# First attention of a hybrid block: the weighted sums of two key tiles in one block of matmuls

## The diff under test

The dictionary `WEIGHED`, which says behind which group which key tile is weighed, gives two key tiles to group 11 (tiles 0 and 1 of the pair whose scores are being formed) and two to group 3 (tiles 2 and 3 of the pair before it); groups 7 and 15 have none. `W` holds all four key tiles of a pair, TensorE waits once for both tiles of a block, and the exponentials of a key tile wait for the same tile of the pair before.

```diff
-    WEIGHED = {7: 0, 11: 1, 15: 2, 3: 3}
+    WEIGHED = {11: (0, 1), 3: (2, 3)}
...
-        W = sb("W", [P, 2, 2, 2, S])
+        W = sb("W", [P, KT, 2, 2, S])
...
             def weigh(p, s, kt):
-                pe.wait_ge(w_ready, UNITS * p + 8 * kt + 8)
                 if kt == 0:
                     pe.wait_ge(loaded_v, 16 * (p + 1))
                     need(pe, o_out, p)
...
-                            mm = nc.tensor.matmul(ps_o[g:g + VW, :], V[:, s, KT * a + kt, j, :], W[:, kt % 2, a, j, 512 * h:512 * h + 512],
+                            mm = nc.tensor.matmul(ps_o[g:g + VW, :], V[:, s, KT * a + kt, j, :], W[:, kt, a, j, 512 * h:512 * h + 512],
...
                     if g in WEIGHED:
-                        d = 4 if WEIGHED[g] == KT - 1 else 3
+                        d = 4 if KT - 1 in WEIGHED[g] else 3
                         if t.has(d):
-                            weigh(t.item(d), t.slot(d), WEIGHED[g])
+                            pe.wait_ge(w_ready, UNITS * t.item(d) + 8 * WEIGHED[g][1] + 8)
+                            for kt in WEIGHED[g]:
+                                weigh(t.item(d), t.slot(d), kt)
...
                         if u % 8 == 0:
-                            need(act, pv_done, KT * p + kt - 1)
+                            need(act, pv_done, KT * (p - 1) + kt + 1)
                         act.wait_ge(sc_ready, UNITS * p + u + 1)
-                        nc.scalar.activation(W[:, kt % 2, a, j, 512 * h:512 * h + 512], sc[:, u % BANKS, :], ACT.Exp).then_inc(w_ready, 1)
+                        nc.scalar.activation(W[:, kt, a, j, 512 * h:512 * h + 512], sc[:, u % BANKS, :], ACT.Exp).then_inc(w_ready, 1)
```

## The computation

```python
attn = jnp.einsum('bqc,bkc->bqk', q * SCALE, k)
rel_h = jnp.einsum('bhwc,hkc->bhwk', r_q, Rh)
rel_w = jnp.einsum('bhwc,wkc->bhwk', r_q, Rw)
attn = (attn.reshape(b * NUM_HEADS, h, w, h, w) + rel_h[:, :, :, :, None] + rel_w[:, :, :, None, :]).reshape(b * NUM_HEADS, n, n)
attn = jax.nn.softmax(attn, axis=-1)
out = jnp.einsum('bqk,bkc->bqc', attn, v)
```

## The kernel as it stood

| | before |
|---|---|
| time, median of 3 | 3699.14 us (3687.67 to 3707.84) |
| profiled execution: time, span | 3691.29 us, 3689.6 us |
| busy share of the span: TensorE, VectorE, ScalarE, GpSimd | 91%, 64%, 52%, 22% |
| maxima, L598 matmul, count and mean | 1536, 449 ns |
| reduction of a ring bank, L710 VectorE, count and mean | 1536, 681 ns |
| exponential of a unit, L672 ScalarE, count and mean | 1536, 609 ns |
| weighing, L624 matmul, count and busy in all | 3072, 366.7 us |
| VectorE idle before L710, until TensorE had filled a bank | 247.6 us |
| ScalarE idle before L672, until TensorE had scores | 489.1 us |

### Profiler output for the unedited kernel

The page is one execution under the profiler, slowest core; times in us unless marked ns, Lnnn a source line. Parts: engine busy times, 40 slices in busy tenths (PEclk is TensorE's granted clock), DMA queues, the critical chain, the costliest instruction groups (busy, mean ns, idle before and its releaser), DMA issues. The chain is left out here.

```text
span 3689.6 us, 80751 instructions
## 1 busy us (share of the span) xinstructions
PE 3341.2 (91%) x25348; PEld 2234.2 (61%) x25349; DVE 2363.7 (64%) x4776; ACT 1914.1 (52%) x4192; POOL 820.8 (22%) x668
## 2 busy tenths in 40 slices
PE   8969999999999999799789999999679999849994
PEld 4645555555555555477555555555368888738883
DVE  6748778878887888277677878777323333373333
ACT  4525666666666666444346666666433333214441
POOL 1021333323233332033300000000111111044441
PEclk9978999999999999899889999999889999859997
DMA  6873333333343332167522222222321111131115
GB/s 191 273 209 52 69 58 65 63 58 68 53 68 58 65 62 48 37 205 219 177 72 71 66 63 67 69 67 64 98 61 56 55 55 43 35 87 52 50 51 159
DMA packets 215477, 317.20 MB, mean 86 GB/s; under 512 B 41462, under 2 KB 159255, under 8 KB 210008
## 3 DMA queue, kind: packets, MB, share of 16 engines
q1 hardware_dynamic: 192934, 267.74, 28.6%
q0 software_dynamic: 13392, 33.12, 3.4%
q10 hardware_dynamic: 9048, 14.99, 1.4%
HBM read 184.92 MB, written 129.63 MB: 85 GB/s over the span
## 5 line engine op out<-in xcount | busy, mean ns | idle before, releaser
L710 DVE TENSOR_REDUCE a_Mh<-a_ring 128x1 f32<-128x512 f32 x1536 | 960.1, 681 | 247.8 <-PE a_ring L598 247.6
L672 ACT ACTIVATE a_W<-a_sc 128x512 f32<-128x512 f32 x1536 | 793.4, 609 | 489.3 <-PE a_sc L611 489.1
L598 PE MATMUL a_ring<-a_K,a_Qh 63*128 63x512 f32 x1536 | 628.5, 449 | 37.1 <-POOL a_Qh L554 33.5
L937 ACT ACTIVATE a_W<-a_sc 128x512 f32<-128x512 f32 (+3 forms) x1152 | 507.8, 492 | 284.6 <-PE a_sc L881 270.1
L977 DVE TENSOR_REDUCE a_Mh<-a_ring 128x1 f32<-128x512 f32 (+3 forms) x1152 | 566.8, 550 | 130.9 <-PE a_ring L864 95.7
L611 PE MATMUL a_sc<-a_Qh,a_K 64*128 64x512 f32 x1536 | 564.8, 418 | 5.4 <-DMA a_Qh<-a_Mt 1.8
L611 PE MATMUL a_sc<-a_Ql,a_K 64*128 64x512 f32 x1536 | 540.5, 401 | 0.0
L611 PE MATMUL a_sc<-a_Qh,a_E 64*128 64x512 f32 x1536 | 531.5, 395 | 0.0
L859 PE MATMUL a_ring<-a_K,a_A 48*128 48x512 f32 (+3 forms) x1152 | 434.6, 442 | 31.8 <-DMA a_K<-scratch_khi 26.9
L877 PE MATMUL a_sc<-a_A,a_K 49*128 49x512 f32 (+3 forms) x1152 | 401.4, 406 | 0.1
L611 PEld LDWEIGHTS a_sc<-a_Qh,a_K 64*128 64x128 f32 x1536 | 267.9, 186 | 218.3 <-issue 123.1
(11 more groups left out here) (254 smaller groups left out, 5675.2 us busy)
## 6 DMA issues: line engine op xcount, KB each, us to landing
a_X<-scratch_relw SPq DMA_DIRECT2D x96, 256.0 KB, 4.9
a_K<-scratch_khi SPq DMA_DIRECT2D x288, 64.0 KB, 2.5
a_V<-scratch_v SPq DMA_DIRECT2D x96, 136.0 KB, 2.9
scratch_relh<-n_relh SPq DMA_DIRECT2D x8, 1536.0 KB, 5.5
scratch_relw<-n_relw SPq DMA_DIRECT2D x8, 1536.0 KB, 9.5
a_X<-scratch_qT SPq DMA_DIRECT2D x96, 128.0 KB, 4.0
a_X<-scratch_relh SPq DMA_DIRECT2D x96, 128.0 KB, 4.1
scratch_ctx<-a_octx POOLq DMA_DIRECT2D x192, 64.0 KB, 2.4
```

Of the source, the lines that this page charges most:

```text
L598: nc.tensor.matmul(ring[:, b, :], Qh[rows, s, j, c * P:c * P + P], K[rows, s, j, :], start=True, stop=True).then_inc(max_ready, 1)
L672: nc.scalar.activation(W[:, kt % 2, a, j, 512 * h:512 * h + 512], sc[:, u % BANKS, :], ACT.Exp).then_inc(w_ready, 1)
L710: nc.vector.tensor_reduce(Mh[:, t.slot(d), j, c, a:a + 1], ring[:, bank, :], AX.X, ALU.max).then_inc(max_used, 1)
L937: nc.scalar.activation(W[:, c % 4, j, o:e], sc[:, (2 * i + j) % BANKS, 0:e - o], ACT.Exp).then_inc(w_ready, 1)
```

## A guess before measuring

TensorE was taken as busy throughout, with VectorE's maxima setting part of its pace. A pair grows from 25.80 to 26.6 us; 46 x 0.8 = 37 us on 3699 gives 3736 us, range 3712 to 3760.

## On the chip

Change in run time: +1.9%.

| | before | after |
|---|---|---|
| time, median | 3695.46 us (6 runs, 3687.67 to 3707.84) | 3773.84 us (6 runs, 3753.90 to 3777.12) |
| ratio | | 1.0191, interval 1.0168 to 1.0215 |
| span of the profiled execution | 3689.6 us | 3772.0 us |
| first attention, from its first to its last `octx` (the multiplication that finishes a pair: VectorE L699 before, L700 after) | 329.4 to 1536.5: 1207.1 us | 330.7 to 1600.2: 1269.5 us |
| weighing matmuls, busy | 366.7 us | 348.3 us |

By the two medians the change made the kernel 78.4 us slower, and the ratio amounts to some 71 us (62 to 80 by its interval), where 37 were forecast.

What follows compares the result with a forecast made beforehand.

Steps and rivals of the forecast that it cites:

- the direction: Whole kernel: slower given 0.77, within half a per cent 0.13, faster 0.1.
- the mechanism that was named: First attention: VectorE's maxima set part of TensorE's pace; doubled blocks lengthen each idle stretch from about 1.2 to 3.0 us.
- the term for VectorE's pace: First attention: 20.8 us VectorE work plus 2 x 3.0 idle less 0.2 is 26.6, 0.8 more; 37 us over 46 pairs.
- The step that failed: First attention: waits for W and for V aren't on the path before or after the change; no time given to them.
- The gain that the prediction held possible: Joins saving block entry and exit, 0.35 us each, if the ring doesn't hold TensorE: 32 us fewer, 3667 us; faster 0.1.

## Afterwards

### Why the change was slower, and by twice the forecast

**The main cause.** The change took away the block of weighing matmuls behind group 15, the last group of a pipeline step, and that block had covered two waits at the start of the next step. One is for the transfer of the transposed maxima into `Qh`; the other is for the ring of three banks, whose last entry in a step and first in the next share bank 0, so that VectorE must empty the ring first. With both waits taken away (the maxima transposed two groups earlier, the ring's banks counted on from step to step) the first attention of the changed kernel took 1224.1 us instead of 1269.5, against 1207.1 before the change: 45.4 of its 62.4 us. Taking away the ring's wait alone gave nothing (1270.5 us), and moving the transposition alone gave 16.4 us (1253.1 us), since TensorE then stood idle for 1.05 us for the ring in the place of 1.34 us for the transfer. With the block behind group 15 kept and only the other two key tiles joined, the kernel took 3703.59 us, a ratio of 1.0008 (0.9984 to 1.0032) to the kernel before. The earlier transposition and the banks counted on were not tried on the kernel before; its trace from 330 to 1470 us shows TensorE waiting once, for 0.7 us, for this transfer, and no matmul waiting for the ring, so there was little there for them to take away.

**How near it was before.** These are the last hand-overs of a step in the trace of before, first from the timeline of VectorE, then from that of TensorE:

```profile
832.79 0.27 DVE L705 CAST a_Mt<-a_ring 16x128 fp32r<-16x128 f32 x1
832.99 2.46 DVE L710 TENSOR_REDUCE a_Mh<-a_ring 128x1 f32<-128x512 f32 x4
```

```profile
833.98 0.40 PE L598 MATMUL a_ring<-a_K,a_Qh 63*128 63x512 f32 x1
...
834.38 1.91 PE L624 MATMUL a_ps_o<-a_W,a_V 128*17 128x512 f32 x16
836.22 0.49 PE L611 MATMUL a_sc<-a_Qh,a_K 64*128 64x512 f32 x1
836.23 0.50 PE L598 MATMUL a_ring<-a_K,a_Qh 63*128 63x512 f32 x1
```

VectorE began its copy of the transposed maxima at 832.79 and the first matmul that needs them began at 836.22, 3.43 us later, with a block of 1.9 us in between. In the changed kernel the copy began at 805.26 and that matmul at 808.26: the way from the copy to the matmul took 3.0 us even though TensorE was waiting for it. So some 0.4 us were to spare, and the block of 1.9 us that made them was taken away. The ring was covered in the same way: VectorE had emptied it at 832.99 + 2.46 = 835.45, while the block still ran, and the next maximum began at 836.23.

**Right: the direction and the mechanism that was named.** The prediction said that VectorE's reductions set the pace, that a block twice as long leaves VectorE idle for 3.0 us instead of 1.2, and that TensorE can't win that back over eight groups with three banks. VectorE's idle stretches behind the blocks came out at 2.66 and 2.90 us. With the row maxima taken over half the columns, so that VectorE was quick, the changed kernel with the earlier transposition took 3655.30 us and the kernel before 3661.17: the long block costs through VectorE's pace, not by itself. And with the full maxima and both waits at the step's start taken away, VectorE reduced the 16 banks between two blocks in one run of 9.75 us. From 330 to 1440 us the weight loads of the maxima waited for VectorE for 90.4 us in all there, against 26.0 before the change, though TensorE's matmuls leave no gap.

**Mis-sized: the term for VectorE's pace.** It was put at 0.8 us a pair, 37 us in all. With both waits at the step's start taken away, a pair takes 26.22 us against 25.80, so it is about 0.4 us, and 17.0 us over the whole first attention. The prediction had 20.8 us of VectorE's work and two idle stretches of 3.0 us, less 0.2. The two idle stretches behind the blocks of the changed kernel sum to 2.66 + 2.90 = 5.56 us, not 5.8, and its busy time was 20.57 us a pair, not 20.80.

**The step that failed.** The prediction settled the question of new waits in one sentence, "Waits for W and for V aren't on the path before or after". That is true (the weighing matmuls waited for `W` for 1.0 us in all after the change), but it looks only at the waits whose lines the diff touches. The sum took it that a step begins like any other group, and had no term for what the block behind group 15 covered. What a matmul block hides isn't listed in a profile, since a hidden wait leaves no idle time; it had to be looked for at the places that the blocks were taken from. Taking away the block behind group 7 alone, its key tile joined to that of group 11, cost 5.2 us of the first attention; behind group 15 stood the hand-over to the next step, with a DMA that had been issued late (transposed at group 13, needed at group 0) and a bank used twice in a row. The two waits are worth 45.4 us of the first attention. That the forecast was only 25 us short of its 62.4 is luck: the term for VectorE's pace had been put 20 us too large (37 against 17.0), which hid a part of the missing one.

**The gain that the prediction held possible.** The prediction gave a small chance to 32 us saved by entering and leaving fewer blocks, if the ring didn't hold TensorE back. It didn't occur, and where VectorE was quick (maxima over half the columns) the two joins gave 24.84 us a pair against 24.92, 0.08 us instead of 0.7, with 0.29 us of waiting for the ring at the step's start still in it. What the joins would save without that wait wasn't measured.

**Not in the first attention.** The profiled execution grew by 82.4 us, of which 62.4 are explained above. The stretch from the last `octx` of the first attention to the first of the second grew from 369.2 to 382.2 us, at a lower granted clock (last section); the second attention from there on took 736.4 and 740.9 us. The long form isn't bound to the joined blocks: the kernel before with short maxima, whose blocks were not joined, showed it too (383.3 us). The mean granted clock of a whole execution isn't bound to them either: it lay between 0.936 and 0.945 for the kernel before, and between 0.938 and 0.945 after the change. At 0.945 the kernel before took 3688.22 to 3691.05 us in three executions and the changed one 3753.90 in one; at 0.939 they took 3707.11 us in one and 3773.68 to 3775.78 in three. So at like clocks the change costs some 63 to 69 us, nearly all of it the 62.4 us of the first attention. The other 13 to 19 us of the 82.4 go with the clock that the two profiled executions happened to get (0.944 before, 0.939 after). Whether the change makes the lower clock more frequent was not shown.

On the wait for the transfer, the Trainium skill's page "DMA: Bandwidth & Descriptors" says under "Rules for kernel authors" to issue a DMA early, compute, and wait on its semaphore late, so that its fixed cost overlaps. The trace agrees: with the transposition, and so its DMA, two groups earlier, the waits for this DMA in the steady stretch (53.4 us) were gone. On the ring, the page "Perfetto Trace Analysis" of the Trainium skill says under "Optimizing Tensor Performance" that independent groups of matmuls should rotate through different PSUM banks, so that emptying one overlaps the next. The trace agrees: with the transposition moved alone, the one place where two matmuls of the ring in turn used the same bank is where TensorE stood idle for 1.05 us.

### What to carry to other kernels

Before a block of work is moved or joined, look at what runs underneath it at its old place: transfers issued shortly before it and needed shortly behind it, and buffers that are free only because the block gave another engine time. The start of a step of a software pipeline is the place to look first, since rotations that don't divide evenly (34 entries on three banks) and the last hand-overs of a step meet there. And when a wait is taken away and the gain stays out, read the timeline at the same place again: here a second wait stood under the first, only about 0.3 us shorter (1.05 us against 1.34), and only taking away both showed their worth.

### What the runs showed of the hardware that was not expected

The second attention begins after some 20 us in which TensorE has next to nothing to do (0.72 us busy from 1836 to 1856 us before the change), and its clock is then granted at 0.50, 1.2 GHz (from 1924 to 1948 us after the change). Before the change, the clock was back at 1.00 (2.4 GHz) from 1884 us on; after the change TensorE was busy throughout from 1948 to 1998 us and the granted clock of that stretch was 0.54. The next rows are the same stretch in the two traces, counted from the last `octx` of the first attention (the first row before, the second after; columns: stretch, its length, busy PE, PEld, DVE, ACT, POOL with counts, granted clock, DMA share, GB/s):

```profile
1884.00:1934.00 50.00, 49.52 (x553) 28.47 (x549) 39.54 (x86) 34.39 (x79) 3.08 (x4) 1.00 0.21 63
```

```profile
1948.00:1998.00 50.00, 49.94 (x368) 28.68 (x366) 27.62 (x56) 23.21 (x52) 1.59 (x2) 0.54 0.16 41
```

TensorE did 368 matmuls there in place of 553. In the profiled executions of the eight kernels of this study, the stretch from the last `octx` of the first attention to the first of the second goes with the mean granted clock of the whole execution: 369.2 and 369.9 us at 0.944 and 0.945, 377.6 us at 0.941, and 382.2 to 383.5 us in the five at 0.938 and 0.939. What was changed in the first attention does not sort them: the kernel before has the shortest stretch, and with short maxima nearly the longest. So some 14 us between single executions can come from there.
